# Order of the run-in of a four-layer attention and FFN kernel: two GpSimd products gated, the first head pair placed by head, one addition moved to ScalarE

### What does this kernel compute?

```python
x = x + attn_a(layernorm(x), Wq, Wk, Wv, Wfc)      # softmax over the 16 heads of one token
x = x + ffn(layernorm(x), Wq, Wkv, Ws, Wo, bo)
x = x + attn_b(layernorm(x), W_qkv, W_out)
x = x + ffn(layernorm(x), Wq, Wkv, Ws, Wo, bo)

def attn_a(x, Wq, Wk, Wv, Wfc):                    # 16 heads of 8
    Q, K, V = heads(x @ Wq.T), heads(x @ Wk.T), heads(x @ Wv.T)
    scores = einsum('bshd,bstd->bsht', Q, K) / sqrt(8)
    return merge(einsum('bsht,bstd->bshd', softmax(scores), V)) @ Wfc.T

def ffn(x, Wq, Wkv, Ws, Wo, bo):                   # 8 heads of 64
    s = sigmoid(x @ Ws)
    scores = s where it is among the token's top 3, else 0
    q, k, v = heads(x @ Wq), heads(x @ Wkv)
    attn = softmax(q * 64**-0.5 @ k.T)             # 512 x 512 per head
    proj = einsum('bhtd,hde->bhte', attn @ v, Wo) + bo
    return einsum('bhte,bth->bte', proj, scores)
```

### What does the change do?

GpSimd's product of scores for tile 2 of batch 1 waits until `f_xn` is written, and that of tile 3 until the second head's rows of q are placed. The placing of the first pair goes by head: head 0's rows of q, then `k_lo`, then head 1's rows of q; the first head's scores wait for that head's parts only. The gate's addition 1 + exp(-x) goes from VectorE to ScalarE, right behind the exponential, in all 16 periods. In the first period the last three tasks of batch 1's layer A and the normalisation behind them (`f_norm`, with GpSimd's `f_rstd`) stand one slot later.

```diff
--- before.py
+++ after.py
@@ -189,6 +189,8 @@
         qk_hi_ready = sem("qk_hi_ready")
         qk_lo_ready = sem("qk_lo_ready")
         rows_placed = [sem("rows_placed0"), sem("rows_placed1")]
+        first_head = sem("first_head")
+        first_q_moved = sem("first_q_moved")
         pads_done = sem("pads_done")
         v_ready = sem("v_ready")
         misc_full = sem("misc_full")
@@ -203,6 +205,7 @@
         scale_ready = sem("scale_ready")
         scale_t_ready = sem("scale_t_ready")
         gate_exp_ready = sem("gate_exp_ready")
+        g_den_ready = sem("g_den_ready")
         g_compared = sem("g_compared")
         g_marks_ready = sem("g_marks_ready")
         gate_ready = sem("gate_ready")
@@ -249,6 +252,7 @@
         WO_ADD = 15
         GATE_SLOTS = (3, 9)
         NORM_SLOT, XN_SLOT = (13, 16)
+        FIRST_NORM_SLOT = 14
 
 
         A_NORM, A_XN, A_XT, A_QKV = 13, 13, 16, (17, 18, 21, 23)
@@ -265,7 +269,7 @@
 
         REST_SCORES, REST_SOFTMAX, REST_EXP = {2: 33, 3: 35}, {1: 36}, {0: 32, 1: 36}
         REST_VALUES, REST_SUMS, REST_RECIP, REST_NORMALISE = (38, 39, 40, 41), (36, 40), 40, 42
-        REST_OT, REST_FC, REST_ADD = 43, 44, 44
+        REST_OT, REST_FC, REST_ADD = 44, 45, 45
 
 
         G_SCALE = {1: "3-", 11: "0", 17: "1", 23: "2"}
@@ -673,7 +677,7 @@
                         scale_step(s, int(pair))
                     if u == G_MARKS:
                         gate_marks(p.n)
-                    if u == G_F_RSTD and p.phase != "last":
+                    if u == (G_F_RSTD if p.phase != "first" else FIRST_NORM_SLOT) and p.phase != "last":
                         f_rstd_step(p.n + 1)
                     side_slot(p.tail, p.tail_m, u + UNITS)
                     side_slot(p.head, p.head_m, u)
@@ -685,7 +689,9 @@
             a_scores_step(1, 0)
             a_scores_step(1, 1)
             f_rstd_step(0)
+            pool.wait_ge(f_xn_ready, 1)
             a_scores_step(1, 2)
+            pool.wait_ge(first_q_moved, 2)
             a_scores_step(1, 3)
             period(first_period())
             with pool.Fori(0, A_LOOP) as k:
@@ -727,6 +733,8 @@
                 if name == "logits":
                     nc.scalar.activation(g_exp[:, :, :], misc[:, 0:NT * FH].rearrange("p (t h) -> p t h", t=NT),
                                          ACT.Exp, scale=-1.0).then_inc(gate_exp_ready, 1)
+                    act.wait_ge(gate_exp_ready, seq_of(n, task)[0] + 1)
+                    nc.scalar.activation(g_den[:, :, :], g_exp[:, :, :], ACT.Copy, bias=1.0).then_inc(g_den_ready, 1)
                 if name == "gate_t":
                     nc.scalar.activation(gate_t[0:FH, :], misc[0:FH, :], ACT.Copy).then_inc(gate_t_ready, 1)
                 if name[:5] == "scale":
@@ -744,6 +752,9 @@
                 s, name = seq_of(n, task)
                 p = int(name[1])
                 if p:
+                    if phase == "first" and p == 1:
+                        act.wait_ge(first_head, 4)
+                        act.wait_ge(first_q_moved, 2)
                     act.wait_ge(rows_placed[(p - 1) % 2], (s * (NP // 2) + ((p - 1) // 2 + 1)) * PAIR_ROWS)
                 elif phase != "start":
                     act.wait_ge(rows_placed[1], s * (NP // 2) * PAIR_ROWS)
@@ -756,8 +767,11 @@
                 act.wait_ge(qk_hi_ready, 2)
                 for a, own in enumerate((LOW, HIGH)):
                     for rows in (LOW, HIGH):
-                        nc.scalar.activation(k_twice[rows, 0, a, :], k_hi[own, :].bitcast(fp32), ACT.Copy)\
-                            .then_inc(rows_placed[0], 16)
+                        ins = nc.scalar.activation(k_twice[rows, 0, a, :], k_hi[own, :].bitcast(fp32), ACT.Copy)
+                        if a == 0:
+                            ins.then_inc(first_head, 1)
+                        else:
+                            ins.then_inc(rows_placed[0], 16)
 
             def exp_step(n, u):
                 act.wait_ge(max_ready, n * UNITS + (u + 1))
@@ -885,7 +899,7 @@
             tail()
 
 
-        F_LINKS = 5
+        F_LINKS = 4
         A_LINKS = 4
         REST_LINKS = len(REST_SOFTMAX)
         START_LINKS = 2 * A_LINKS - REST_LINKS + len(OWN_SCORES) + len(OWN_VALUES)
@@ -897,6 +911,7 @@
         def _(dve):
 
             dve.sem_inc(a_prod_used, 2)
+            dve.sem_inc(rows_placed[0], PAIR_ROWS - 2 * 16)
             dve.sem_inc(b_x_done, 1)
             def split_weights():
                 dve.wait_ge(w_hi_beside, 4)
@@ -978,8 +993,7 @@
             def gate_step(links, n, part):
 
                 if part == 0:
-                    dve.wait_ge(gate_exp_ready, n + 1)
-                    links.link(nc.vector.tensor_scalar(g_den[:, :, :], g_exp[:, :, :], 1.0, None, ALU.add))
+                    dve.wait_ge(g_den_ready, n + 1)
                     links.link(nc.vector.reciprocal(g_sig[:, :, :], g_den[:, :, :]))
                     mine = g_sig[:, :, :].rearrange("p t (h o) -> p t h o", o=1).to_broadcast([P, NT, FH, FH])
                     other = g_sig[:, :, :].rearrange("p t (o h) -> p t o h", o=1).to_broadcast([P, NT, FH, FH])
@@ -992,16 +1006,23 @@
                                                    in1=g_sig[:, :, :], op0=ALU.is_lt, op1=ALU.mult)\
                         .then_inc(gate_ready, 1)
 
-            def place_first_q():
-
-                dve.wait_ge(qk_hi_ready, 1)
-                for a, (own, other) in enumerate(((LOW, HIGH), (HIGH, LOW))):
-                    nc.vector.tensor_tensor(q_rows[other, 0, a, 0, :], START_BANK["q0"][own, :],
-                                            q_hi[own, :].bitcast(fp32), ALU.subtract).then_inc(rows_placed[0], 16)
-                    nc.vector.tensor_copy(q_rows[own, 0, a, :, :],
-                                          q_hi[own, :].bitcast(fp32).rearrange("p (o t) -> p o t", o=1)
-                                          .to_broadcast([FD, 2, T])).then_inc(rows_placed[0], 16)
-                dve.sem_inc(qk_lo_ready, 1)
+            def place_first_q(a):
+
+                if a == 0:
+                    dve.wait_ge(qk_hi_ready, 1)
+                own, other = ((LOW, HIGH), (HIGH, LOW))[a]
+                low = nc.vector.tensor_tensor(q_rows[other, 0, a, 0, :], START_BANK["q0"][own, :],
+                                              q_hi[own, :].bitcast(fp32), ALU.subtract)
+                high = nc.vector.tensor_copy(q_rows[own, 0, a, :, :],
+                                             q_hi[own, :].bitcast(fp32).rearrange("p (o t) -> p o t", o=1)
+                                             .to_broadcast([FD, 2, T]))
+                if a == 0:
+                    low.then_inc(first_head, 1)
+                    high.then_inc(first_head, 1)
+                    dve.sem_inc(qk_lo_ready, 1)
+                else:
+                    low.then_inc(first_q_moved, 1)
+                    high.then_inc(first_q_moved, 1)
 
             def max_step(n, u):
                 dve.wait_ge(scores_ready, n * UNITS + (u + 1))
@@ -1257,7 +1278,7 @@
                         s, pair = seq_of(n, OUT_SLOTS[u])
                         out_step(s, int(pair))
                     if phase != "last":
-                        if u == NORM_SLOT:
+                        if u == (NORM_SLOT if phase != "first" else FIRST_NORM_SLOT):
                             f_norm(links, n + 1, p.tail != "b")
                         if u == XN_SLOT:
                             f_xn_step(n + 1)
@@ -1328,8 +1349,9 @@
                 f_xn_step(0)
                 lower_parts(-1, "xt+")
                 a_scores_sum(1, 1)
-                place_first_q()
+                place_first_q(0)
                 lower_parts(-1, "k0+")
+                place_first_q(1)
                 a_softmax(links, 1, 0, start_max)
                 max_step(0, 0)
                 max_step(0, 1)
@@ -1409,7 +1431,13 @@
             def scores_step(n, u):
                 h, t = u // NT, u % NT
                 p, a = h // 2, h % 2
-                if u % PAIR == 0:
+                if isinstance(n, int) and n == 0 and u == 0:
+                    pe.wait_ge(qk_lo_ready, 2)
+                    pe.wait_ge(first_head, 4)
+                elif isinstance(n, int) and n == 0 and u == NT:
+                    pe.wait_ge(first_q_moved, 2)
+                    pe.wait_ge(rows_placed[0], PAIR_ROWS)
+                elif u % PAIR == 0:
                     pe.wait_ge(qk_lo_ready, n * 2 * NP + (2 * p + 2))
                     pe.wait_ge(rows_placed[p % 2], (n * (NP // 2) + (p // 2 + 1)) * PAIR_ROWS)
 
```

### Where does the old version spend its time?

The page is one execution under the profiler, slowest core; times in us unless marked ns, Lnnn a source line. Parts: engine busy times, 40 slices in busy tenths (PEclk is TensorE's granted clock), DMA queues, the critical chain, the costliest instruction groups (busy, mean ns, idle before and its releaser), DMA issues.

```text
span 1210.7 us, 21089 instructions
## 1 busy us (share of the span) xinstructions
PE 1112.8 (92%) x6568; PEld 783.7 (65%) x6568; DVE 856.8 (71%) x1663; ACT 848.5 (70%) x2002; POOL 445.4 (37%) x280
## 2 busy tenths in 40 slices
PE   3258999898999989899999999999999999999998
PEld 1145567575766757566776777677677767767675
DVE  7898886969779696986656666665666657565543
ACT  4056776767678677767868786886868688686774
POOL 7754955838386593840212112021211202121100
PEclk8579999999999999999999999999999999999999
DMA  4013232233233133233323332332343233234340
GB/s 122 0 44 82 49 88 69 62 87 80 57 80 84 46 87 87 52 79 87 74 58 87 87 72 58 95 82 56 87 95 81 51 93 87 54 85 96 88 96 10
DMA packets 56597, 88.85 MB, mean 73 GB/s; under 512 B 8552, under 2 KB 15216, under 8 KB 56560
## 3 DMA queue, kind: packets, MB, share of 16 engines
q1 hardware_dynamic: 56560, 88.38, 31.0%
HBM read 3.68 MB, written 2.10 MB: 5 GB/s over the span
## 4 chain that ended last, share of the span: by engine, by line
PE 70%; DVE 18%; issue 5%; ACT 4%; POOL 1%; DVEq 0%; DMA 0%; ACTq 0%; POOLq 0%
PE heads_out L1441 15%; PE turned L1426 14%; PE scores L1418 8%; PE scores L1419 7%; PE side L1454 4%; DVE neg_max L1008 4%; DVE a_s L1060 4%; PE misc L1369 3%; PE misc L1371 3%; PE misc L1370 3%; PE side L1477 3%; DVE s_o L1094 3%; ACT probs L764 2%; PE misc L1396 1%; PE side L1465 1%
## 5 line engine op out<-in xcount | busy, mean ns | idle before, releaser
L1008 DVE TENSOR_REDUCE neg_max<-scores 128x1 f32<-128x512 f32 x512 | 343.8, 680 | 139.3 <-PE scores L1419 139.2
L764 ACT ACTIVATE probs<-scores,neg_max 128x512 f32<-128x512 f32 x512 | 356.4, 696 | 69.5 <-DVE neg_max L1008 68.1
L770 ACT ACTIVATE probs_t<-turned 128x512 f32<-128x512 f32 x512 | 308.3, 602 | 93.3 <-PE turned L1426 90.9
L1426 PE MATMUL turned<-ident,probs 128*128 128x128 f32 x2048 | 312.6, 275 | 23.6 <-ACT probs L764 22.3
L1426 PEld LDWEIGHTS turned<-ident,probs 128*128 128x128 f32 x2048 | 247.9, 141 | 93.7 <-ACT probs L764 45.9
L624 POOL TENSOR_TENSOR scale_w<-gate,recip 128x512 f32<-128x512 f32 x63 | 65.9, 1046 | 543.5 <-DVE recip L1013 426.4
L1418 PE MATMUL scores<-k_lo,q_rows 128*128 128x512 f32 x512 | 259.1, 506 | 6.0 <-DVE k_lo L975 5.1
L1441 PE MATMUL heads_out<-probs_t,v_sb 128*64 128x512 f32 x1008 | 230.2, 598 | 0.0
L1419 PE MATMUL scores<-k_twice,q_rows 128*128 128x512 f32 x512 | 203.5, 398 | 0.0
L1441 PEld LDWEIGHTS heads_out<-probs_t,v_sb 128*64 128x64 f32 x1008 | 66.8, 136 | 117.8 <-issue 116.0
L1418 PEld LDWEIGHTS scores<-k_lo,q_rows 128*128 128x128 f32 x512 | 97.8, 191 | 68.5 <-issue 55.4
(11 more groups left out here) (194 smaller groups left out, 1524.7 us busy)
## 6 DMA issues: line engine op xcount, KB each, us to landing
q_rows<-q_hi SPq DMA_DIRECT2D x126, 256.0 KB, 3.7
k_twice<-k_hi SPq DMA_DIRECT2D x252, 128.0 KB, 2.8
q_rows<-q_lo SPq DMA_DIRECT2D x126, 128.0 KB, 3.7
out_dram<-x_all SPq DMA_DIRECT2D x7, 256.0 KB, 2.5
x_all<-in_L_attn_a_x_dram SPq DMA_DIRECT2D x2, 256.0 KB, 3.2
probs_t<-in_L_ffn_Wkv_dram SPq DMA_DIRECT2D x1, 512.0 KB
probs_t<-in_L_ffn_Wq_dram SPq DMA_DIRECT2D x1, 256.0 KB
wo<-in_L_ffn_Wo_dram SPq DMA_DIRECT2D x1, 256.0 KB
```

The lines of the kernel that those rows point to most:

```text
L764: nc.scalar.activation(probs[:, u % 4, :], scores[u % 3][:, :], ACT.Exp, bias=neg_max[:, u:u + 1], accum_out=row_sum[:, u:u + 1]).then_inc ...
L770: nc.scalar.activation(probs_t[:, h % 4, :, t * P:(t + 1) * P], turned[u % 2][:, :].rearrange("p (c q) -> p c q", c=NT), ACT.Copy)\
L1008: nc.vector.tensor_reduce(neg_max[:, u:u + 1], scores[u % 3][:, :], AX.X, ALU.max, negate=True)\
L1426: last = nc.tensor.transpose(tile_of(turned[u % 2], c), probs[:, u % 4, c * P:(c + 1) * P], ident[:, :])
```

### What were the times without the change?

| | |
|---|---|
| time, median of 3 | 1212.85 us (1212.69 to 1212.91) |
| time of the profiled execution | 1212.49 us |
| its span | 1210.7 us |
| busy: TensorE (PE), VectorE (DVE), ScalarE (ACT), GpSimd (POOL) | 92%, 71%, 70%, 37% |
| PE's first scores start at | 67.20 us |
| granted TensorE clock, 40 slices of 30 us | 0.8, 0.5, 0.7, 0.9, then 0.9 or more |
| PE's wait for `v_sb` in the first period, longest | 5.9 us |
| PE's wait for `s_o` (L1107) before the transposes of L1465 in the first period | 2.9 us |

### Did it help?

Faster: a run takes 1.0% less time than it did.

The changed kernel takes 1200.03 us (median of 4 runs, 1199.49 to 1201.27) beside 1212.77 us for the kernel before (4 runs): ratio 0.9899, 95% interval 0.9882 to 0.9916, so 12.7 us less. TensorE is busy 93% now, VectorE 70%, ScalarE 71%, GpSimd 37%.

A forecast was written before the change was run, and what follows sets the result against it. VectorE's serial chain was taken to bound the kernel up to the first scores, and VectorE to set the pace in the first stretch. Terms 4.1 + 3.5 + 2.9 + 0.3 + 1.0 - 1.0 = 10.8 us less gave 1202.0 us, range 1197.5 to 1207.0.

The forecast's parts named there:

- the two waits: Before the first scores, GpSimd's delayed products free f_xn (4.1 us) and the first q copy (3.5 us).
- A microsecond off the run-in comes off the end: Time taken from the VectorE chain ahead of TensorE's full stretches should come off the kernel's end, microsecond for microsecond.
- The gate's addition: First period: moving it to ScalarE, which finishes long before, takes 2.9 us off VectorE's chain.
- ScalarE's addition: Extra instruction and wait in 16 periods, perhaps 0.1 us each where TensorE waits for ScalarE: 1 us cost in all.
- The placing by head: Before the first scores: one subtraction and one copy move back, but VectorE still does them before the first maximum; 0.3 us gain.
- The later slot: End of batch 1 in the first period: takes perhaps 1 us off TensorE's wait for s_o.

The follow-up runs named there:

- the changed kernel's second trace: The changed kernel run once more with no edit: 1200.45 us (4 runs), ratio 0.9909 against the kernel before.

### Why was the prediction right in sum, and where its terms were wrong?

**The main cause.** The change makes the kernel 12.7 us faster, and most of it is two waits given to GpSimd. In the run-in VectorE's chain was held twice by GpSimd's elementwise products: the four f_xn operations took 5.17 us and take 1.11 now, the first copy of q took 4.22 us and takes 0.69. With these two waits alone the old kernel went from 1212.71 to 1205.01 us; with the two waits alone taken out, the changed kernel went from 1200.03 up to 1207.80. The forecast had 7.6 us for them, from the undisturbed twins of the same instructions, and this step held.

**A microsecond off the run-in comes off the end.** The forecast took this from TensorE's being full later (139.14 of 140 us). It held: without the two waits ScalarE's copy of `gate_t` starts 8.3 us later in the first period than in the changed kernel, and still 8.2 us later in the last.

**The gate's addition was counted in the wrong place.** The forecast took the whole 2.95 us of VectorE's addition off the first period's chain, since ScalarE would do it early. The engine was not slow at adding: it waited for a GpSimd product, and with the addition gone the comparison two instructions behind it waited for the same product, 2.87 us instead of 0.43. The gate's step shrank by 0.6 us only, and later in the first period nothing of it was left: with the addition back on VectorE `gate_t` of that period started 0.29 us later, no more than f_xn had started later in that execution. The failing step is to price a stretched instruction without asking what contends next while the product still runs.

**ScalarE's addition was given the wrong sign.** The forecast charged 1 us for an extra instruction and wait on ScalarE in 16 periods. Moved alone, the addition made the kernel 2.1 us faster (ratio 0.9982, 0.9973 to 0.9991); put back on VectorE in the changed kernel, it cost 2.5 to 2.9 us (1202.92 against 1200.45 and 1200.03). In the five periods after the first, while layer A runs beside the FFN and VectorE is busy about 112 of 135 us, a period takes about 71.62 us with the addition on ScalarE and 71.8 with it on VectorE, 0.8 to 1.0 us together. It is the same contention on a smaller scale: there too a GpSimd product is running when VectorE comes to the addition, and in the kernel before each addition ends within 0.04 us of the product, after 0.44 to 0.59 us. In the later periods no product runs beside it, the addition takes 0.17 us, and a period takes 70.2 us either way. The kernel before in its fourth and in its eighth period:

```profile
298.12 4.56 POOL L490 TENSOR_TENSOR a_prod<-a_p,s_qkv 128x2048 f32<-128x2048 f32 x1
302.15 0.57 DVE L982 TENSOR_SCALAR g_den<-g_exp 128x32 f32<-128x32 f32 x1
...
586.25 0.17 DVE L982 TENSOR_SCALAR g_den<-g_exp 128x32 f32<-128x32 f32 x1
```

In the chain of waits of that fourth period the addition stands with 0.51 us. In the changed kernel the product has almost ended when the comparison comes, which takes 0.46 us instead of 0.42, and the gate's step is no longer in that chain:

```profile
286.64 4.57 POOL L494 TENSOR_TENSOR a_prod<-a_p,s_qkv 128x2048 f32<-128x2048 f32 x1
291.03 0.46 DVE L1000 TENSOR_TENSOR g_gt<-g_sig 128x256 f32<-128x256 f32 x1
```

The rest of the 2.1 us in the traces is one longer period, 73.2 us, in which TensorE's clock fell.

**The placing by head was undersized.** The forecast gave it 0.3 us, as VectorE has to place the second head's rows in any case. Beside the two waits it is worth about 1.9 us up to the second pair's k_lo, by two traces. With all rows placed first, the first scores wait for all four of ScalarE's k copies, and VectorE, done with its placing, waits 1.0 us for them and 1.2 us for the next q; with head 0 first they start 1.6 us earlier, while VectorE places the second head, and it waits for no scores and 0.8 us for the next q. The forecast looked at VectorE's work and not at its wait for the scores. TensorE's clock is not what made the difference: in the changed kernel's second trace the first scores ran at 1.2 GHz (0.63 us a matmul) as in the kernel with the two waits alone, in the first at 2.4 GHz (0.39 us), and the k_lo came 17.8 and 17.6 us behind the start of f_xn, against 19.5 with the two waits alone. The placing and the later slot together brought the time from 1205.01 us (the two waits alone) to 1202.92 us (the whole change but the addition).

**The later slot was oversized.** The forecast had 1 us. With the old slots TensorE's 2.9 us wait for s_o comes back, yet `gate_t` of the first period starts only 0.2 us later, because in the changed kernel TensorE waits 2.5 us for the exponentials at the same time. The later slot mostly put one wait in the place of another. The run with the old slots was 1.7 us slower than the first changed runs at the median and 1.3 slower than the second ones, but the times overlap, and in its trace 1.5 us is a fall of the clock in the second period, behind the tasks that the slots move.

**The clock in the later periods.** TensorE waits 1.05 us for q_lo at the same place in each of the five periods. In the kernel before, the product behind one of these waits ran at the lower level, in the changed kernel it did not:

```profile
153.08 0.79 PE L1369 MATMUL misc<-xt_lo,w_hi 128*128 128x512 f32 x1 [1.05 <-DVE q_lo L975]
153.67 0.63 PE L1370 MATMUL misc<-xt_hi,w_lo 128*128 128x512 f32 x1
```

```profile
143.42 0.50 PE L1391 MATMUL misc<-xt_lo,w_hi 128*128 128x512 f32 x1 [1.05 <-DVE q_lo L990]
143.75 0.40 PE L1392 MATMUL misc<-xt_hi,w_lo 128*128 128x512 f32 x1
```

That is 1.4 us of the 12.1 us between the two spans; with 9.7 us in the first period and 1.0 us from the addition in the five following ones the sum is whole. Whether the change keeps the clock up there, or these executions were lucky, is not settled: all three traces with the addition on VectorE have one such period, and one of five with it on ScalarE.

**The sum.** Forecast 10.8 us, measured 12.7: the two waits as forecast, the addition in later periods instead of the first, ScalarE's charge not paid, the placing by head larger, the slot smaller, and a clock term that was not in the sum. Only the two waits came out at the stated size. That the other terms, 3.2 us forecast and 5.0 measured, came no further apart is luck: too much was counted for the addition in the first period and for the slot, too little for the placing and for the later periods.

**Which instructions wait.** Beside a running product, f_xn (TENSOR_SCALAR), the copy (CAST), the addition (TENSOR_SCALAR) and the comparison of g_sig with itself (TENSOR_TENSOR) were stretched to its end. A TENSOR_REDUCE of 128x2048 (2.28 us), subtractions with one operand in PSUM (0.68 us) and the reciprocal (0.34 us) were not. The Trainium skill, "SBUF — State Buffer", section "Who interferes with whom", says that VectorE and GpSimd share one pair of ports as an exclusive lock, which a copy, cast or tensor_scalar in a two-port mode, or an operation with two SBUF inputs, can need, and that tensor_reduce never contends on trn2. The trace agrees, down to the comparison's 2.87 us: the product ended at 71.32 us and the comparison at 71.59.

### What carries over to other kernels?

When a VectorE instruction is stretched to the end of a GpSimd product, order the product behind it if the product has slack: two semaphore waits were worth 7.7 us here, and the gated products were still ready in time. When the stretched instruction goes to another engine, the next contending one can take over its wait: look at what follows before the product ends, not only at the long one. And when one engine prepares inputs in parts, look at what the first consumer really needs: scores that waited for all parts started 1.6 us later here, and the engine that had prepared them then waited for the scores.

### What was not expected of the hardware?

An addition that takes 0.17 us on VectorE took 3.02 us in the first period and 0.44 to 0.59 us in six later ones, whatever was left of the GpSimd product beside it. And TensorE's clock differed between executions behind the same work: the first scores of the changed kernel ran at 2.4 GHz in one trace and at 1.2 GHz in the other, and the same wait of 1.05 us in front of the same product was followed by the lower level in some executions and not in others, 1.4 to 1.5 us each time.
